# Sums of squares by three halving additions, and chunk 0's early y_lo ahead of the last tile's gating

## The edit

The one strided reduction over eight tiles (`tensor_reduce`) becomes three contiguous additions in place in `e2` (four tiles onto four, two onto two, one onto one into `ysum`), each waiting for the one before it by a new semaphore, `ysum_fold`. In the first seven groups chunk 0's early y_lo is issued ahead of `gate_last`, not after it; `gate_last` and its order in the last group stay as they are. PE's wait for the carried part (`e2_off`) stands after chunk 0's projection, ahead of the first squares. The list of semaphores that VectorE starts at one gets `ysum_fold` as well.

```diff
@@ -230 @@
+        ysum_fold = sem("squares_folded")
...
@@ -622,11 +623,12 @@
                     project_x(m0 + TPG + 2)
                 e.wait_ge(wo_hi_ok, done(n + 1))
                 e.wait_ge(wo_lo_ok, done(n + 1))
-                e.wait_ge(e2_off, done(n + 1))
                 e.wait_ge(y_diag, done(n + 1))
                 for c in range(CH):
                     q = g * CH + c
                     out_chunk(g, q, c, c % 2)
+                    if c == 0:
+                        e.wait_ge(e2_off, done(n + 1))
                     if c % 2 == 0:
 
                         e.wait_ge(ms_ok, done(q))
...
@@ -1090,7 +1092,11 @@
                                 ALU.subtract).then_inc(ylo_ok, 1)
                 e.wait_ge(ysq_ok, done(q + 1))
                 e.wait_ge(pe_var, done(q - 1) if c >= 1 else done(q))
-                e.tensor_reduce(ysum[:, r, :], e2[:, :, :].rearrange("p k t -> p t k"), AX.X, ALU.add).then_inc(ysum_ok, 1)
+                e.tensor_tensor(e2[:, 0:4, :], e2[:, 0:4, :], e2[:, 4:8, :], ALU.add).then_inc(ysum_fold, 1)
+                e.wait_ge(ysum_fold, done(2 * q + 1))
+                e.tensor_tensor(e2[:, 0:2, :], e2[:, 0:2, :], e2[:, 2:4, :], ALU.add).then_inc(ysum_fold, 1)
+                e.wait_ge(ysum_fold, done(2 * q + 2))
+                e.tensor_tensor(ysum[:, r, :], e2[:, 0, :], e2[:, 1, :], ALU.add).then_inc(ysum_ok, 1)
 
             def accumulate(q, c):
                 e.wait_ge(pe_var, done(q + 1))
@@ -1243,9 +1249,10 @@
                 if not last:
                     silu_x(m, n + 1)
                 y_carried(n)
+                if not last:
+                    e.wait_ge(x_ok, done(m + 1))
+                    prepare_early(g)
                 gate_last(n)
-                if not last:
-                    prepare_early(g)
                 for c in range(CH):
                     q = g * CH + c
                     prepare(q, c)
```

More of the change, by code:

```diff
@@ L970, in _ @@
             for s in (h_lo_ok, wdt_lo_ok, par_ok, sp, dt_cp, taps, tapsc, x_ok, c_ok, z_ok, btok_ok, g_ok, xs_ok, rec,
-                      gl_ok, y_diag, e2_off, ylo_ok, ylo_early, m_blo, m_flo, ysum_ok, ms_ok, acc_ok, ln_st, ln_mv, ln_ve, ln_ok, m_xlo, m_m1, m_m3,
+                      gl_ok, y_diag, e2_off, ylo_ok, ylo_early, m_blo, m_flo, ysum_fold, ysum_ok, ms_ok, acc_ok, ln_st, ln_mv, ln_ve, ln_ok, m_xlo, m_m1, m_m3,
                       m_m2, m_si, m_g, m_glo, m_r):
```

## The computation

```python
y = y * jax.nn.silu(gate)                        # [b, l, 8192]
yg = y.reshape(b, l, G, GROUP_SIZE)              # 8 groups of 1024 channels
var = jnp.mean(yg * yg, axis=-1, keepdims=True)
y = (yg * jax.lax.rsqrt(var + EPS)).reshape(b, l, DIN) * norm_w
return y @ out_proj_w.T                          # [b, l, 512]
```

## Where the time went without the edit

| | before |
|---|---|
| time, median of 3 runs | 1818.46 us (1818.12 to 1819.92) |
| profiled execution | 1820.41 us, its span 1818.6 us |
| PE busy | 1763.6 us, 97% of the span |
| VectorE (DVE) busy | 1392.7 us, 77% |
| ScalarE (ACT) busy | 1127.5 us, 62% |
| GpSimd (POOL) busy | 721.1 us, 40% |
| mean granted TensorE clock | 0.991 |
| sums of squares, L1093 | 64 of 1980 ns (median), first at 198.9, last at 1608.7 us |

### Profiler output for the unedited kernel

One profiled execution on the slowest core, in us unless ns is written; L12 is line 12 of the kernel. 1 busy time (PEld: TensorE's weight loads), 2 busy tenths in 40 slices (PEclk: granted clock), 3 DMA queues, 4 the chain that ended last, 5 costly groups with the idle time before them and its releaser, 6 DMA issues.

```text
span 1818.6 us, 32926 instructions
## 1 busy us (share of the span) xinstructions
PE 1763.6 (97%) x10359; PEld 1480.6 (81%) x10359; DVE 1392.7 (77%) x1503; ACT 1127.5 (62%) x2125; POOL 721.1 (40%) x696
## 2 busy tenths in 40 slices
PE   6999999999999999999999999999999999799998
PEld 5788788888888888878887888888887887678877
DVE  7788868886888778886888688877888688874444
ACT  3788638873788368854887388827885488332221
POOL 1356225541555136512662156414661356323310
PEclk8999999999999999999999999999999999899999
DMA  4233113220232022301331133202330233102201
GB/s 161 97 117 103 42 37 118 103 76 25 90 121 98 6 83 107 121 17 52 110 115 58 35 98 105 97 6 96 112 104 22 71 100 107 45 16 81 78 19 41
DMA packets 58054, 140.42 MB, mean 77 GB/s; under 512 B 7120, under 2 KB 18672, under 8 KB 49840
## 3 DMA queue, kind: packets, MB, share of 16 engines
q1 hardware_dynamic: 58032, 140.13, 23.1%
HBM read 137.49 MB, written 2.62 MB: 77 GB/s over the span
## 4 chain that ended last, share of the span: by engine, by line
PE 75%; issue 11%; DVE 8%; POOL 4%; ACT 1%; SPq 0%; DMA 0%; DVEq 0%; POOLq 0%; ACTq 0%
PE pz L433 7%; PE pz L435 7%; PE pz L434 7%; PE px L433 7%; PE px L435 7%; PE px L434 7%; PE pd L510 6%; PE pw L520 4%; PE pw L499 4%; PE pd L533 4%; PE pd L535 4%; PE pd L534 4%; PE pw L490 3%; DVE ysum L1093 2%; DVE u L982 1%
## 5 line engine op out<-in xcount | busy, mean ns | idle before, releaser
L765 ACT ACTIVATE L<-Ab,a_col 128x128 f32<-128x128 f32 x1024 | 306.9, 388 | 13.4 <-POOL a_col L1385 5.8
L982 DVE SCALAR_TENSOR_TENSOR u<-px,convx,u 128x1022 f32<-128x1022 f32 (+2 forms) x216 | 276.1, 1278 | 26.0 <-DVE u L982 10.0
L433 PE MATMUL pz<-hT_hi,wz_hi 128*128 128x512 f32 (+1 forms) x664 | 272.6, 410 | 0.9 <-DVE u L982 0.9
L433 PE MATMUL px<-hT_hi,wx_hi 128*128 128x512 f32 (+1 forms) x664 | 268.0, 404 | 0.4 <-DVE u L982 0.4
L435 PE MATMUL px<-hT_hi,wx_lo 128*128 128x512 f32 (+1 forms) x664 | 261.5, 394 | 0.0
L435 PE MATMUL pz<-hT_hi,wz_lo 128*128 128x512 f32 (+1 forms) x664 | 260.9, 393 | 0.0
L434 PE MATMUL pz<-hT_lo,wz_hi 128*128 128x512 f32 (+1 forms) x664 | 259.7, 391 | 0.0
L434 PE MATMUL px<-hT_lo,wx_hi 128*128 128x512 f32 (+1 forms) x664 | 259.5, 391 | 0.0
L1018 DVE TENSOR_TENSOR L<-L,G 128x1024 f32<-128x1024 f32 x128 | 168.5, 1355 | 89.8 <-ACT L L777 89.8
L533 PE MATMUL pd<-wo_hi,y_hi 128*128 128x512 f32 x512 | 205.0, 400 | 4.1 <-DVE y_lo L1081 4.1
L294 POOL TENSOR_TENSOR xsd<-xs,w_st 128x384 f32<-128x384 f32 x126 | 102.2, 832 | 252.8 <-DVE xs L1024 252.8
(11 more groups left out here) (166 smaller groups left out, 3649.5 us busy)
## 6 DMA issues: line engine op xcount, KB each, us to landing
Ab<-acum_scr SPq DMA_DIRECT2D x64, 1024.0 KB, 4.6
wx_raw<-in_wpair SPq DMA_DIRECT2D x73, 256.0 KB, 3.0
wz_raw<-in_wpair SPq DMA_DIRECT2D x73, 256.0 KB, 3.1
wo_raw<-in_wo SPq DMA_DIRECT2D x64, 256.0 KB, 2.6
wx_raw<-in_w1T SPq DMA_DIRECT2D x10, 256.0 KB, 2.9
wz_raw<-in_w3T SPq DMA_DIRECT2D x10, 256.0 KB, 2.9
wo_raw<-in_w2T SPq DMA_DIRECT2D x10, 256.0 KB, 2.9
y<-in_hT SPq DMA_DIRECT2D x4, 512.0 KB, 5.9
```

The costliest lines, as they stand in the source:

```text
L433: e.matmul(ps[0:rows, b, :], w_hi[:, k, 0:rows], hT_hi[:, k, t], start=(k == 0), stop=False)
L765: a = e.activation(L[:, h, c, :], Ab[:, h, c * P:(c + 1) * P], ACT.Relu, bias=a_col[:, c, h:h + 1], scale=-1.0)
L982: e.scalar_tensor_tensor(u3[:, :, back:LEN], ps[:, :, 0:LEN - back], w(TAPS - 1 - back), u3[:, :, back:LEN], ALU.mult, ALU.add).then_inc(s ...
```

## A guess before measuring

PE was taken to bound the kernel, so only its waits at a group's end count. Seven groups at 0.77 us (5.4 us) and about 2.2 us in the last make 7.6 us: 1811.0 us, range 1806.5 to 1815.0.

## On the chip

The kernel needs nearly the same time, 0.42% less.

The changed kernel takes 1811.51 us (median of six runs, 1810.2 to 1815.24) against 1819.57 us for the one before, measured with it: a ratio of 0.9958, 95% interval 0.9947 to 0.9968, 8.06 us less. The forecast was 1811.0 us. The profiled execution took 1815.24 us, its span 1813.4 us; it is the longest of the six.

The account below looks back on a forecast made before the run.

Parts of the forecast that it names:

- 1.46 us had been estimated: DVE's sum as three dependent additions of about 0.67, 0.41 and 0.28 us, about 0.05 us between them, against 1.97 us.
- The moved y_lo hands its gain back: At a group's end: PE starts chunk 0's projection 0.59 us sooner, but waits longer at the squares; the gain is given back.
- The first pair: First two chunks at a group's end: chunk 1's sum ends at about 400.2 against 400.28; 0.1 us gained.
- the delay: Moved y_lo pushes the last tile's gating, y_hi, square and chunk 0's sum 1.08 us later on DVE.
- 0.77 us a group: Gain forecast for each of the first seven groups, both pairs of chunks together; 5.4 us in seven.
- the second pair: Second two chunks at a group's end: sums come 1 us sooner, PE does not, and its wait of 0.67 us goes.
- The last group: y_lo isn't moved there: the long wait shrinks by 1.0 us and small later ones go, about 2.2 us.
- The way to the other side: Additions cost as much as the reduction; the 1.08 us delay holds PE in seven groups, 1826 us; slower by over 0.2%: 0.04.

Follow-up runs that it names:

- e2: Not a run: the buffer of eight tiles that the sums of squares are read from, and in which the additions work in place.

## Looking back

### Why the prediction was right

**What bounds the kernel.** The forecast held that PE bounds it and that only PE's waits at a group's end count. The runs agree: DVE lost 36.3 us of work and the kernel got 8.06 us faster (1819.57 to 1811.51 us, ratio 0.9958, interval 0.9947 to 0.9968), since PE was already busy through the rest of each group.

**The main cause.** The sums of squares reach PE sooner because the additions read `e2` in order. A sum took 1.97 us as one reduction with 512 bytes between the elements of a sum, and takes 1.47 us as three additions; 1.46 us had been estimated. With the additions alone, and y_lo left where it was, the kernel took 1806.67 us, 13.1 us under its kernel before, and PE's 18 waits for the sums (13.3 us) shrank to one of 2.1 us. That the stride is what the reduction pays for is shown by the kernel before with its reduction reading neighbours (it then sums the wrong elements, so only its time counts): one reduction took 1.21 us, and the kernel 1806.25 us in one run.

The Trainium skill, page "Vector Engine (DVE) Microarchitecture Reference", section 5.2, says that a port streams at its full rate only while its elements come in runs of at least two adjacent words, and gives 1.0417 ns a column and about 75 ns an instruction. By those figures 1024 columns in order are an estimate of 1.14 us, and this case's 1.21 us agrees to 0.07. In its table, taken from another operation, one source that hops 4 KiB at every element takes 1.73 ns a column and all in order 1.054, 1.64 times; here the reduction with its hop of 512 bytes takes 1.63 times as long as in order (1.98 against 1.21 us).

**The moved y_lo hands its gain back.** The first pair is chunks 0 and 1: PE sums their `ysum` with small matmuls behind chunk 0's projection, and so waits there for chunk 1's sum. The forecast held that PE starts chunk 0 0.59 us sooner and then waits for that sum, as the last tile's gating, its y_hi and its square all come 1.08 us later, so that 0.1 us is left at the first pair. Measured, 0.10 us is left: the wait at the start is gone and the one before chunk 1's squares grew from 0.63 to 1.36 us. The figure came right by luck: 1.08 us later, with two sums shorter by 0.5 us each, leaves chunk 1's sum 0.08 us later and not 0.1 sooner. The term that was off is the delay. In the kernel before, the first gating step started 2.98 us after PE had begun the projection ahead of the chunks; in the changed kernel it is 3.90 us, a delay of 0.92 us, and the two shorter sums make up for a little more than that. With the additions alone PE keeps the wait of 0.59 us ahead of chunk 0, but the one for chunk 1's sum goes altogether: a group takes 193.51 us and not 194.19. The move alone, with the strided reduction, made the kernel slower: 1829.76 us against 1819.78, ratio 1.0058 (1.0038 to 1.0077). Inside the change it costs what two medians measured side by side differ by, 1810.42 us for the whole change against 1806.67 for the additions alone, 3.75 us. So the change is a gain of 13 us and a loss of about 4.

**The sum.** 0.77 us a group was forecast and 0.93 measured in each of six groups (195.13 to 194.20 us a group). The term short by 0.13 is the second pair, chunks 2 and 3: more goes there than the wait of 0.67 us. From the first of the small matmuls to the next projection it was 1.19 us before (411.61 to 412.80) and is 0.39 us now (414.35 to 414.74), so that the pair is worth 0.80 us. In seven groups 5.4 us were forecast and 6.2 came, as the first group gained only 0.64 us.

**The last group.** 2.2 us were forecast, 1.0 of them by a shorter long wait. The part from the last group's start to the end is 2.5 us shorter in one profile of the changed kernel and 5.5 in another. The forecast left the clock out. In the first of these profiles the long wait was 2.21 us (2.71 before), the granted clock behind it 0.77, and the projection of chunks 1 and 2 took 14.30 us; in the second the wait was 0.74 us, the clock 1.00, and the same matmuls took 11.25 us. As this part alone differs by 3 us from one execution to the next, it is partly luck that the total of 7.6 us came within 0.5 us of the measured 8.06.

**The way to the other side.** The forecast's worst case was that the additions cost as much as the reduction, so that only the delay stands, 1826 us. The run that had just that, the move with the old reduction, took 1829.8. Some 0.82 us a group is the delay (0.95 had been expected); the rest is TensorE's clock. After a wait of 2.3 us it was granted at half in every second group, from 406.0 to 409.4 us in one of them. The matmuls lost 1.6 us there, of which half came back, as PE then reached chunk 3's squares late enough to find their sum ready.

**PE's wait for the carried part**, set behind chunk 0, was not tried by itself. The trace says that it is worth nothing: the carried part was written at 393.36 in the changed kernel's group, and PE was still on the projection before the chunks, begun at 390.39, for 2.6 us more (its next matmul is chunk 0's first, at 395.98).

### What to carry to other kernels

Where an engine is busy 97% of the time, read its few waits one by one and ask of each moved instruction what now stands behind it: a y_lo put first saved PE 0.59 us ahead of chunk 0 and cost it 1.3 us of the additions' gain one chunk's projection later. A reduction over an outer dimension pays for its stride; halving additions of contiguous blocks did the same sum in 1.47 us in place of 1.97. Changes that come as one should be timed apart, since here one half was worth 13 us and the other minus 4.

### What the runs showed of the hardware that was not expected

- `tensor_reduce` on 128x1024 float32 takes 1.98 us with 512 bytes from element to element and 1.21 us in order, as much as `tensor_tensor` on the same size (1.22 us).
- Dependent DVE additions, each behind a semaphore of the one before, follow within 0.03 to 0.04 us: 0.69 us ends at 398.51 and the next starts at 398.55.
- Behind a wait of 2.3 us in every group TensorE's clock was granted at half in every second group only (granted clock over 13 us around it 0.87, 1.00, 0.87, 1.00), though the waits were alike to 0.01 us. Why is not shown.
- One program, two executions: in the last group a wait of 2.21 us was followed by a granted clock of 0.77 over 14.30 us, and one of 0.74 us by a clock of 1.00, at which the same matmuls took 11.25 us.
